# A cross-attention pair on one core: the first part gets a new order of steps and of loads

## The chip, the core and the metric

One Trainium2 chip, one of its cores. The metric is the device time of the program in microseconds (us), median over runs. The program has one launch; everything below happens inside it.

## What is computed

Two cross-attention layers, one after the other, over 32 batches of 112 queries x 320 channels (20 heads of 16) and a context of 375 tokens x 512. Layer 0 attends over the first 371 tokens ("text") and, with a semantic term, over the last 4 ("ip"). Layer 1 attends over four separate sets of tokens, 0-76, 77-80, 81-84 and 85-374, each with key and value weights of its own, and adds the four results.

```python
q = heads(hidden_states @ to_q_w)
h_txt = _sdpa(q, _heads(ehs_txt @ to_k_w), _heads(ehs_txt @ to_v_w))
h_obj = _sdpa(q, _heads(ehs_obj @ to_k_object_w), _heads(ehs_obj @ to_v_object_w))
h_oth = _sdpa(q, _heads(ehs_oth @ to_k_others_w), _heads(ehs_oth @ to_v_others_w))
h_ip = _sdpa(q, _heads(ehs_ip @ to_k_ip_w), _heads(ehs_ip @ to_v_ip_w))
```

## The kernel before

The program has a first part, done once, and then 32 rounds, one a batch, in which each round also prepares the context of the next (steps whose names end in '). The order of steps inside a round is written out by hand (ORDER) and is the same for every engine: each engine runs through the list and does its share of every step, and counting semaphores hold the shares together. The change touches the first part alone.

**What the first part does.** Keys and values of some tokens need other weights than the rest of their tile of 125 tokens, so they are computed ahead for all batches and parked in DRAM:

- *Special tokens*, three sets of 4 tokens a batch (the 4 ip tokens of layer 0, the two sets of 4 of layer 1), 32 x 4 = 128 rows a set: step spT transposes the 128 rows on TensorE (PE), spk and spv multiply them with the set's key and value weights (tiles wsp, shown as w_kip, w_vobj and so on).
- *Packed groups*: the 40 tokens 85-124, which share a tile with tokens of other sets. Three batches are packed into 120 rows, which gives 11 groups (the last has two batches). Step ipT.n transposes group n, ScalarE (ACT) copies the result out as ip_hi and VectorE (DVE) writes the remainder ip_lo; ipk.n and ipv.n are 12 products each (hi x hi, hi x lo, lo x hi over four chunks), evicted to ip_k and ip_v and stored to ip_k_dram and ip_v_dram. Tiles ip_nat, ip_hi, ip_k and so on have two buffers.
- *rnip*, sums of squares of the ip tokens, and then an inverse square root on GpSimd (POOL), which a step called root in the first round waits for (rnip_done).
- *Split weights*: six weights of 640 KB are loaded into w_raw (three buffers) and split into a hi part by ACT (w_hi) and a lo part by DVE (w_lo). WEIGHTS_AT says ahead of which step this happens.

Steps go through three PSUM banks in turn (work): a step's products need the bank of the step three earlier to be emptied. The steps of the first part are the list SPECIALS, then come the steps with ' for batch 0 (cT, v0, k0, G, kT0, ...), which ACT and DVE begin only when all stores to DRAM have landed.

**Who loads.** Every load and store is issued by one queue, SP, in the order in which it is written, and a wait in it holds up everything written behind it. Before, SP issues twelve loads of special tokens, six weights, the context of batch 0 (ctx_nat), three raw weights, the projection weights and biases, then waits to reload w_raw, stores the special keys and values, and then goes through the groups: load group n+2 when ipT.n is through, store k and v of group n. The group tiles ip_nat are the first two of the special tiles (so the trace calls them sp_nat).

Of the kernel before, what the change touches and what calls it, by code (L numbers as in the profile page):

```python
# [36 lines left out]
EC = E // P  # L37
# [37 lines left out]
SPECIALS = [f"{w}{s}" for s in range(len(SPECIAL)) for w in ("spT", "spk", "spv")] + ["rnip"]  # L75
SPECIALS += [f"{w}.{n}" for n in range(IPN) for w in ("ipT", "ipk", "ipv")]
# [34 lines left out]
WEIGHTS_AT = {"ipT.0": (0, RAW), "ipT.3": (RAW, len(SPLIT_WEIGHTS))}  # L111
# [100 lines left out]
def cross_attention(nc, ins, out):  # L212
    with ExitStack() as ctx:
# [43 lines left out]
        with ExitStack() as early:  # L257
            sp_nat = [sb(f"sp_nat{s}", [P, E], stack=early) for s in range(len(SPECIAL))]
            spT = sb("spT", [P, EC, P], stack=early)
            sp_sq = sb("sp_sq", [P, EC, P], stack=early)  # L260
            ones = sb("ones", [P, S], stack=early)
            w_raw = [sb(f"w_raw{n}", [P, EC, C], stack=early) for n in range(RAW)]
            sp_k = [sb(f"sp_k{s}", [P, H, 2, D], F32R, stack=early) for s in range(len(SPECIAL))]
            sp_v = [sb(f"sp_v{s}", [P, C], stack=early) for s in range(len(SPECIAL))]
            with ExitStack() as before_ip:
                wsp = [[sb(f"w_{n}{name}", [P, EC, C], stack=before_ip) for n in "kv"] for _, name in SPECIAL]
            ip_hi = [sb(f"ip_hi{n}", [P, EC, IPB * IPR], F32R, stack=early) for n in range(2)]
            ip_lo = [sb(f"ip_lo{n}", [P, EC, IPB * IPR], F32R, stack=early) for n in range(2)]
            ip_k = [sb(f"ip_k{n}", [IPB * IPR, H, 2, D], F32R, stack=early) for n in range(2)]
            ip_v = [sb(f"ip_v{n}", [IPB * IPR, C], stack=early) for n in range(2)]  # L270
            ip_nat = [t[0:IPB * IPR, :] for t in sp_nat[0:2]]
# [36 lines left out]
        special_in, weights_in, small_in = sem("special_in"), sem("weights_in"), sem("small_in")  # L308
# [34 lines left out]
        N_SPECIAL = (NSP + 2) * len(SPECIAL)  # L343
        N_WEIGHTS = 3 * len(wc)
# [9 lines left out]
        def _(sp):  # L354
# [22 lines left out]
            load_ctx(0)
            raws = list(SPLIT_WEIGHTS.values())
            for n in range(RAW):
                sp.dma_start(w_raw[n][:], ins[raws[n]].rearrange("(e p) c -> p e c", p=P)).then_inc(raw_in[n], 16)  # L380
            for n, name in (("q0", "L0_xattn_W_q"), ("o0", "L0_xattn_W_out"), ("q1", "L1_xattn_to_q_w"), ("o1", "L1_xattn_to_out_w")):
                for k, (c0, rows) in enumerate(KC):
                    sp.dma_start(wc[n][0:rows, k, :], ins[name][c0:c0 + rows, :]).then_inc(weights_in, 16)
            load_x(0)
            for l, name in enumerate(("L0_xattn_b_out", "L1_xattn_to_out_b")):
                sp.dma_start(bias[l][:], ins[name].rearrange("(a c) -> a c", a=1).to_broadcast([S, C])).then_inc(small_in, 16)
            sp.dma_start(smask[:], ins["fside_S_0"].rearrange("(s a) -> s a", a=1)).then_inc(small_in, 16)

            for n in range(RAW, len(raws)):
                sp.wait_ge(w_lo_done, n - RAW + 1)  # L390
                sp.dma_start(w_raw[n % RAW][:], ins[raws[n]].rearrange("(e p) c -> p e c", p=P)).then_inc(raw_in[n], 16)
# [13 lines left out]

            load_ip(0)
            load_ip(1)
            for n in range(IPN):
                rows, r0 = ip_rows(n), n * IPB * IPR
                if n + 2 < IPN:  # L410
                    sp.wait_ge(*banks.full("first", None, f"ipT.{n}"))
                    load_ip(n + 2)
                sp.wait_ge(*banks.emptied("first", None, f"ipk.{n}"))
                sp.dma_start(ip_k_dram[r0:r0 + rows, :], ip_k[n % 2][0:rows, :, :, :].rearrange("p h t d -> p (h t d)").bitcast(F32))\
                    .then_inc(ip_k_stored[n % 2], 16)
                sp.wait_ge(*banks.emptied("first", None, f"ipv.{n}"))
                sp.dma_start(ip_v_dram[r0:r0 + rows, :], ip_v[n % 2][0:rows, :]).then_inc(ip_v_stored[n % 2], 16)
            sp.wait_ge(sp_stored, 2 * len(SPECIAL) * 16)
# [4 lines left out]
            sp.wait_ge(w_lo_done, len(SPLIT_WEIGHTS))  # L423
# [99 lines left out]
        def _(pe):  # L523
# [63 lines left out]
            def special(step):  # L587
                w = work_bank("first", None, step)
                if step == "rnip":
                    pe.wait_ge(sq_done, 1)  # L590
                    pe.wait_ge(ones_made, 1)
                    mm = product(w[0:S, 0:B * NIP], [(ones[:], sp_sq[:, e, :]) for e in range(EC)])
                elif step.startswith("ip"):
                    kind, n = step[:3], int(step[4:])
                    if kind == "ipT":
                        pe.wait_ge(ip_in[n % 2], (n // 2 + 1) * 16)
                        mm = transposes(w, [ip_nat[n % 2][:, e * P:(e + 1) * P] for e in range(EC)])
                    else:
# [5 lines left out]
                else:
                    kind, s = step[:3], int(step[3])
                    if kind == "spT":
                        mm = transposes(w, [sp_nat[s][:, e * P:(e + 1) * P] for e in range(EC)])
# [4 lines left out]
                mm.then_inc(work_full, 1)
# [316 lines left out]
        def _(dve):  # L929
# [9 lines left out]
            def masks():  # L939

                v.memset(V0_flat[:], 0.0)
                v.memset(V1_flat[:], 0.0)
                v.memset(V1to[:], 0.0)
                v.memset(V1x[:], 0.0)
                for tile in (kA0, ctx_hi, ctx_lo):
                    v.memset(tile[:].bitcast(F32), 0.0)
# [5 lines left out]
                v.memset(quad_one[:, QUAD:QUAD + 1], 1.0)  # L952
                v.memset(V0[:, :, :, DEN:DEN + 1], 1.0)
# [237 lines left out]
```

## Time and profile before

| | |
|---|---|
| median of 3 runs | 2991.33 us (2991.25 to 2992.37) |
| the profiled execution | 2994.49 us, of which its trace spans 2992.7 us |
| PE busy in the trace | 2815.9 us (94%) |
| PE busy in the first 136.2 us | 70.69 us |

Times in the trace count from its first instruction; the device time of the same execution holds 1.8 us more around it. PE is TensorE, PEld its weight loads, SPq the queue that issues the DMAs. A DMA share of 1 means that all 16 DMA engines were busy; 0.2 is about three of them.

### The profile page before, as it was taken

The page shows a single profiled execution, that of the slowest core. Times are in us where ns is not written, and L with a number is a line of the kernel's source. Part 1 is how long each engine was busy: PE and PEld are TensorE (multiplying, and loading weights), DVE is VectorE, ACT ScalarE, POOL GpSimd, SP SyncE. Part 2 cuts the span into 40 slices and gives each one's busy share as a digit, 9 for nine tenths or more (in the row PEclk, how much of TensorE's full clock was granted, in tenths as well). Part 3 has the DMA queues.
Part 4 walks back from the last instruction along what each step waited for, and adds up shares of the span by engine and source line. Part 5 has one row for each costly group of instructions (what it writes and reads, how often), then busy time and mean ns, then how long its engine had stood idle before and what let it go on. Part 6 is the DMA issues. An engine that isn't in the chain of part 4 may idle for free.

```text
span 2992.7 us, 83110 instructions
## 1 busy us (share of the span) xinstructions
PE 2815.9 (94%) x35288; PEld 2339.1 (78%) x35288; DVE 1931.6 (65%) x4324; ACT 1425.3 (48%) x3570; POOL 223.0 (7%) x169
## 2 busy tenths in 40 slices
PE   3699999999999999999999999999999999999997
PEld 2678878788878778888777888887888787788885
DVE  2266666676766667666666666666767666676664
ACT  1245544545454544554454555445454545545543
POOL 2000000000000000000000000000000000000000
PEclk8999999999999999999999999999999999999997
DMA  6200000000000000000000000000000000000000
GB/s 190 86 16 20 20 16 8 20 18 20 20 20 8 16 18 20 20 20 19 6 18 18 20 20 20 16 7 20 18 20 20 20 8 15 18 20 20 20 8 3
DMA packets 68664, 68.17 MB, mean 23 GB/s; under 512 B 32140, under 2 KB 51308, under 8 KB 68300
## 3 DMA queue, kind: packets, MB, share of 16 engines
q1 hardware_dynamic: 68300, 62.86, 7.1%
q8 instruction: 285, 4.67, 0.6%
q14 instruction: 79, 0.65, 0.1%
HBM read 51.86 MB, written 10.98 MB: 21 GB/s over the span
## 4 chain that ended last, share of the span: by engine, by line
PE 87%; DVE 7%; ACT 4%; issue 1%; DMA 1%; SPq 0%; DVEq 0%; ACTq 0%
PE work L527 50%; PE work L541 9%; PE scores L696 9%; DVE qB L1061 4%; PE heads_out L733 4%; PE heads_out L715 4%; PE scores L683 4%; PE heads_out L721 3%; PE heads_out L737 2%; PE work L747 2%; ACT V L781 1%; DVE kB L1055 1%; ACT attT L781 1%; DVE part L1112 1%; ACT kA L781 1%
## 5 line engine op out<-in xcount | busy, mean ns | idle before, releaser
L1061 DVE TENSOR_REDUCE qB<-scores 112x4 fp32r<-112x16 f32 (+3 forms) x800 | 577.0, 772 | 88.6 <-PE scores L683 88.5
L881 ACT ACTIVATE prob<-scores 125x448 f32<-125x448 f32 (+1 forms) x960 | 498.1, 555 | 36.5 <-PE scores L696 34.7
L1078 DVE TENSOR_TENSOR quad<-work,quad 125x448 f32<-125x448 f32 (+1 forms) x480 | 299.9, 625 | 190.3 <-PE work L527 163.0
L527 PE MATMUL work<-prob_hi,Gh 125*125 125x448 f32 (+1 forms) x960 | 373.9, 390 | 0.0
L527 PE MATMUL work<-prob_hi,Gl 125*125 125x448 f32 (+1 forms) x960 | 350.3, 365 | 0.0
L1073 DVE SCALAR_TENSOR_TENSOR quad<-prob,prob_hi 125x448 f32<-125x448 f32 (+1 forms) x480 | 296.1, 617 | 29.4 <-ACT prob L881 28.4
L879 ACT ACTIVATE prob_hi<-scores 125x448 fp32r<-125x448 f32 (+1 forms) x480 | 268.4, 559 | 94.4 <-PE scores L696 94.4
L482 POOL TENSOR_TENSOR t_f<-t_sq,minus_half 112x16 f32<-112x16 f32 x64 | 125.2, 1957 | 2415.8 <-DVE t_sq L1086 2415.8
L696 PE MATMUL scores<-qTA,kA 32*125 32x112 f32 (+1 forms) x3840 | 245.1, 284 | 1.6 <-ACT prob L881 1.6
L781 ACT ACTIVATE khl<-work 125x320 fp32r<-125x320 f32 (+1 forms) x192 | 83.8, 437 | 337.3 <-PE work L527 337.3
L696 PEld LDWEIGHTS scores<-qTA,kA 32*125 32x125 f32 (+1 forms) x3840 | 185.9, 184 | 60.5 <-issue 41.8
L696 PE MATMUL scores<-qTB,kB 32*125 32x112 f32 (+1 forms) x3840 | 229.8, 269 | 0.0
L781 ACT ACTIVATE oT<-heads_out 128x112 f32<-128x112 f32 (+1 forms) x320 | 117.3, 366 | 216.2 <-PE heads_out L721 146.2
L527 PEld LDWEIGHTS work<-prob_hi,Gh 125*125 125x125 f32 (+1 forms) x960 | 176.5, 184 | 36.7 <-issue 5.5
L781 ACT ACTIVATE kA<-work 128x375 fp32r<-128x375 f32 x320 | 152.6, 491 | 109.0 <-PE work L541 107.7
L696 PEld LDWEIGHTS scores<-qTB,kB 32*125 32x125 f32 (+1 forms) x3840 | 187.3, 185 | 0.0
L527 PEld LDWEIGHTS work<-prob_hi,Gl 125*125 125x125 f32 (+1 forms) x960 | 177.3, 185 | 12.2
L1004 DVE SCALAR_TENSOR_TENSOR kB<-work,is_hi,row_of 128x375 fp32r<-128x375 f32 x160 | 94.0, 605 | 125.9 <-ACT kA L781 125.4
L683 PE MATMUL scores<-kA,qTA 32*112 32x376 f32 x1280 | 138.8, 420 | 37.6 <-DVE qB L1061 28.5
L541 PE MATMUL work<-ident,khl 125*128 125x125 f32 x960 | 159.3, 280 | 3.5 <-DVE qB L974 0.7
L974 DVE SCALAR_TENSOR_TENSOR khl<-work,khl 125x320 fp32r<-125x320 f32 (+1 forms) x192 | 93.6, 488 | 93.8 <-ACT khl L781 93.8
L683 PEld LDWEIGHTS scores<-kA,qTA 32*112 32x112 f32 x1280 | 61.6, 169 | 110.4 <-issue 99.4
(211 smaller groups left out, 6359.5 us busy)
## 6 DMA issues: line engine op xcount, KB each, us to landing
ctx_nat<-in_ctx SPq DMA_DIRECT2D x32, 750.0 KB
x_nat<-in_x SPq DMA_DIRECT2D x32, 140.0 KB, 8.5
out<-y_out SPq DMA_DIRECT2D x32, 140.0 KB, 2.0
v_bd<-sp_v_dram SPq DMA_DIRECT2D x32, 100.0 KB
khl<-ip_k_dram SPq DMA_DIRECT2D x32, 100.0 KB
ip_k_dram<-ip_k SPq DMA_DIRECT2D x10, 300.0 KB, 2.7
sp_nat<-in_ctx SPq DMA_DIRECT2D x10, 240.0 KB
V<-ip_v_dram SPq DMA_DIRECT2D x32, 50.0 KB
```

Source lines behind the costliest of these rows:

```text
L482: return nc.gpsimd.tensor_tensor(dst, src, minus_half[:].to_broadcast(src.shape), ALU.pow)
L527: mm = nc.tensor.matmul(dst, lhsT, rhs, start=(n == 0), stop=(n == len(pairs) - 1))
L541: mm = nc.tensor.transpose(dst[0:cols, col:col + rows], src, ident[0:rows, 0:rows])
L683: mm = nc.tensor.matmul(scores[0:S, j, 0:TP], qT[layer][0][mine, n, :], kA[layer][mine, n, :], start=True, stop=True)
L696: mm = nc.tensor.matmul(scores[0:rows, j, c * S:(c + 1) * S], keys[layer][mine, n, c * TC:c * TC + rows], qT[layer][half][mine, n, :], sta ...
L715: nc.tensor.matmul(heads_out[j * HROWS:(j + 1) * HROWS, :], V0_flat[0:rows, c, value_columns(0, n * HG + j)], prob[0:rows, n % 2, c, j * S ...
L781: return nc.scalar.activation(dst, src, ACT.Copy, scale=scale)
L879: nc.scalar.activation(prob_hi[0:rows, buf, c, :].rearrange("p (h s) -> p h s", h=HG), src, ACT.Exp)\
L881: nc.scalar.activation(prob[0:rows, buf, c, :].rearrange("p (h s) -> p h s", h=HG), src, ACT.Exp)\
L1061: last = v.tensor_reduce(qB[:, n * HG:(n + 1) * HG, 1, s:s + 1], scores[0:S, 0:HG, t0:t1], AX_X, ALU.max, negate=True)
L1073: v.scalar_tensor_tensor(out=quad[0:rows, n % 2, part, :], in0=prob[0:rows, n % 2, part, :], scalar=2.0, in1=prob_hi[0:rows, n % 2, part, ...
L1078: v.tensor_tensor(quad[0:rows, n % 2, part, :], w[0:rows, 0:GW], quad[0:rows, n % 2, part, :], ALU.mult).then_inc(freed_dve, 1)
```

## The change

SPECIALS is rewritten: the packed groups come first and are pipelined, ipT.n+1 ahead of ipk.n and ipv.n, and the special sets stand between the last four groups. WEIGHTS_AT spreads the splitting of the raw weights over groups 0 and 4 to 7. The group tiles get SBUF of their own, early enough that khl, kA0 and kB0 can reuse it. Each special set has its own semaphore, the products of group 0 wait for their own weight each, and SP's program is written anew. The zeroing of V0, V1, V1to and V1x moves from DVE to POOL, and kA0, ctx_hi and ctx_lo are zeroed in one column only.

```diff
-SPECIALS = [f"{w}{s}" for s in range(len(SPECIAL)) for w in ("spT", "spk", "spv")] + ["rnip"]
-SPECIALS += [f"{w}.{n}" for n in range(IPN) for w in ("ipT", "ipk", "ipv")]
+SPECIALS = ["ipT.0"] + [s for n in range(7) for s in (f"ipT.{n + 1}", f"ipk.{n}", f"ipv.{n}")]
+SPECIALS += ["spT0", "ipT.8", "ipk.7", "ipv.7", "spk0", "spv0", "spT1", "ipT.9", "ipk.8", "ipv.8", "spk1", "spv1", "spT2", "ipT.10",
+             "ipk.9", "ipv.9", "spk2", "spv2", "ipk.10", "ipv.10", "rnip"]
...
-WEIGHTS_AT = {"ipT.0": (0, RAW), "ipT.3": (RAW, len(SPLIT_WEIGHTS))}
+WEIGHTS_AT = {"ipT.0": (0, 2), "ipT.4": (2, 3), "ipT.5": (3, 4), "ipT.6": (4, 5), "ipT.7": (5, 6)}
...
+            load_raw(0)
+            load_ip(0)
+            load_raw(1)
+            load_ip(1)
             for s, names in enumerate((("L0_xattn_W_k_ip", "L0_xattn_W_v_ip"), ("L1_xattn_to_k_object_w", "L1_xattn_to_v_object_w"),
                                        ("L1_xattn_to_k_others_w", "L1_xattn_to_v_others_w"))):
+                t0 = SPECIAL[s][0]
+                sp.dma_start(sp_nat[s][:], ins["ctx_2048"][:, t0:t0 + NSP, :]).then_inc(special_in[s], 16)
                 for i, name in enumerate(names):
+                    sp.dma_start(wsp[s][i][:], ins[name].rearrange("(e p) c -> p e c", p=P)).then_inc(special_in[s], 16)
+            load_raw(2)
+            for n in range(IPN):
+                rows, r0 = ip_rows(n), n * IPB * IPR
+                if n + 2 < IPN:
+                    sp.wait_ge(*banks.full("first", None, f"ipT.{n}"))
+                    load_ip(n + 2)
+                if n == 0:
+                    load_ctx(0)
+                    load_raw(3)
+                    load_weight("q0", "L0_xattn_W_q")
+                elif n == 1:
+                    load_raw(4)
+                    load_weight("q1", "L1_xattn_to_q_w")
+                    load_weight("o0", "L0_xattn_W_out")
+                    load_weight("o1", "L1_xattn_to_out_w")
+                elif n == 2:
+                    load_x(0)
...
+                elif n == 4:
+                    load_raw(5)
+                sp.wait_ge(*banks.emptied("first", None, f"ipk.{n}"))
+                sp.dma_start(ip_k_dram[r0:r0 + rows, :], ip_k[n % 2][0:rows, :, :, :].rearrange("p h t d -> p (h t d)").bitcast(F32))\
+                    .then_inc(ip_k_stored[n % 2], 16)
+                sp.wait_ge(*banks.emptied("first", None, f"ipv.{n}"))
+                sp.dma_start(ip_v_dram[r0:r0 + rows, :], ip_v[n % 2][0:rows, :]).then_inc(ip_v_stored[n % 2], 16)
             for s in range(len(SPECIAL)):
                 sp.wait_ge(*banks.emptied("first", None, f"spk{s}"))
                 sp.dma_start(sp_k_dram[s], sp_k[s][:].rearrange("p h t d -> p (h t d)").bitcast(F32)).then_inc(sp_stored, 16)
                 sp.wait_ge(*banks.emptied("first", None, f"spv{s}"))
                 sp.dma_start(sp_v_dram[s], sp_v[s][:]).then_inc(sp_stored, 16)
...
+            nc.gpsimd.memset(V0_flat[:], 0.0)
+            nc.gpsimd.memset(V1_flat[:], 0.0).then_inc(zeros_made, 1)
...
+                        if n == 0:
+                            pe.wait_ge(w_lo_done, 1 + "kv".index(kind[2]))
...
+                        pe.wait_ge(special_in[s], 48)
...
-            pe.wait_ge(special_in, 16 * N_SPECIAL)
             for step in SPECIALS:
-                if step == "ipT.0":
-                    pe.wait_ge(w_lo_done, 2)
                 special(step)
```

How the rows stand now. The queue SP before, in the middle of the first part: the last raw weights, the stores of the special sets, the first three group loads (called sp_nat here), and the first group stores.

```order
L391 DMA w_raw<-in_L_xattn_to_v_w 128x4x320
L395 DMA sp_k_dram<-sp_k 128x640
L397 DMA sp_v_dram<-sp_v 128x320
L395 DMA sp_k_dram<-sp_k 128x640
L397 DMA sp_v_dram<-sp_v 128x320
L395 DMA sp_k_dram<-sp_k 128x640
L397 DMA sp_v_dram<-sp_v 128x320
L400 DMA sp_nat<-in_ctx 120x1x512 x3
L414 DMA ip_k_dram<-ip_k 120x640
L417 DMA ip_v_dram<-ip_v 120x320
```

SP in the changed kernel, from the last weights of the special sets to the load of group 3 (rows L373 are group loads):

```order
L399 DMA w_voth<-in_L_xattn_to_v_others_w 128x4x320
L384 DMA w_raw<-in_L_xattn_W_k 128x4x320
L373 DMA ip_nat<-in_ctx 120x1x512
L357 DMA ctx_nat<-in_ctx 125x3x512
L384 DMA w_raw<-in_L_xattn_W_v 128x4x320
L387 DMA w_q<-in_L_xattn_W_q 128x2x320
L388 DMA w_q<-in_L_xattn_W_q 64x320
L423 DMA ip_k_dram<-ip_k 120x640
L426 DMA ip_v_dram<-ip_v 120x320
L373 DMA ip_nat<-in_ctx 120x1x512
```

The loads of groups 2 and 3 now stand behind nine weights of 640 KB, and that of group 3 also behind the context of batch 0.

The end of the first part on SP in the changed kernel, the stores of the last two groups, of the special sets, and the first load of the rounds:

```order
L423 DMA ip_k_dram<-ip_k 120x640
L426 DMA ip_v_dram<-ip_v 120x320
L423 DMA ip_k_dram<-ip_k 80x640
L426 DMA ip_v_dram<-ip_v 80x320
L429 DMA sp_k_dram<-sp_k 128x640
L431 DMA sp_v_dram<-sp_v 128x320
L429 DMA sp_k_dram<-sp_k 128x640
L431 DMA sp_v_dram<-sp_v 128x320
L429 DMA sp_k_dram<-sp_k 128x640
L431 DMA sp_v_dram<-sp_v 128x320
L360 DMA khl<-sp_k_dram 4x640
```

Before, the last group's two stores were the last ones, with the load of khl behind them; the six stores of the special sets stood ahead of the groups.

DVE in the changed kernel, at the same place (ip_lo and ip_k of the groups, sp_k of the special sets, then the first steps for batch 0):

```order
L988 SCALAR_TENSOR_TENSOR sp_k<-work,sp_k 128x20x16
L988 SCALAR_TENSOR_TENSOR ip_lo<-work,ip_hi 128x480
L988 SCALAR_TENSOR_TENSOR ip_k<-work,ip_k 120x20x16
L988 SCALAR_TENSOR_TENSOR sp_k<-work,sp_k 128x20x16
L988 SCALAR_TENSOR_TENSOR ip_k<-work,ip_k 120x20x16
L1045 TENSOR_SCALAR rnip<-work 112x128
L1175 MEMSET kA 128x5
L1176 MEMSET attT 64x112
L1177 MEMSET qB 112x640
L988 SCALAR_TENSOR_TENSOR ctx_lo<-work,ctx_hi 128x4x125 x3
```

The special sets' sp_k and rnip, which were DVE's first work behind the masks, are now among its last of the first part, and one small memset (kA) is new ahead of attT.

## Rows read from the trace of the kernel before

**Rows 1.** The page: busy time of the engines.

```profile
PE 2815.9 (94%) x35288; PEld 2339.1 (78%) x35288; DVE 1931.6 (65%) x4324; ACT 1425.3 (48%) x3570; POOL 223.0 (7%) x169
```

**Rows 2.** Windows, first part: us, busy of each engine, clock, DMA share, GB/s.

```profile
0.00:136.20 136.20, 70.69 (x388) 61.89 (x388) 34.68 (x66) 28.88 (x51) 22.44 (x10) 0.90 0.51 151
```

**Rows 3.** Chain of waits in order of time: start us, us, what.

```profile
11.97 10.73 DMA w_voth<-in_L_xattn_to_v_others_w
...
33.87 4.56 PE work L527 x16
...
55.02 7.21 DMA sp_nat<-in_ctx
...
64.91 5.47 PE work L527 x24
...
77.97 3.75 PE work L527 x24
```

**Rows 4.** Timeline, one group: start us, us, engine line; idle before and its releaser.

```profile
75.88 0.57 PE L541 MATMUL work<-ident,sp_nat 120*128 120x120 f32 x4
...
76.90 0.72 SPq L400 DMA_DIRECT2D sp_nat<-in_ctx  x1
...
77.97 0.38 PE L527 MATMUL work<-w_k1ip_hi,ip_hi 128*120 128x320 f32 x1 [1.51 <-DVE ip_lo L974]
...
81.55 0.57 PE L541 MATMUL work<-ident,sp_nat 120*128 120x120 f32 x4
...
94.89 0.72 SPq L400 DMA_DIRECT2D sp_nat<-in_ctx  x1
```

**Rows 5.** Windows, by what the DMA engines carried.

```profile
12.00:21.00 9.00, 0.00 (x0) 0.00 (x0) 2.20 (x19) 0.00 (x0) 0.00 (x0) 1.00 1.07 367
22.00:29.00 7.00, 4.99 (x12) 3.22 (x13) 0.00 (x0) 1.09 (x2) 0.00 (x0) 1.00 1.10 221
55.00:58.00 3.00, 0.00 (x0) 0.00 (x0) 0.00 (x0) 0.00 (x0) 3.00 (x1) 0.50 1.04 403
96.50:97.40 0.90, 0.90 (x8) 0.90 (x8) 0.00 (x0) 0.00 (x0) 0.00 (x0) 1.00 0.02 7
97.50:99.50 2.00, 2.00 (x15) 2.00 (x15) 0.49 (x1) 0.44 (x1) 0.00 (x0) 1.00 0.20 77
180.00:183.50 3.50, 3.50 (x38) 2.81 (x36) 2.79 (x6) 2.58 (x7) 0.00 (x0) 1.00 0.33 128
```

**Rows 6.** DMA issues of the first part: count, KB each, median us to landing.

```profile
ip_v_dram<-ip_v SPq DMA_DIRECT2D x10, 150.0 KB, 2.3
...
sp_nat<-in_ctx SPq DMA_DIRECT2D x12, 64.0 KB, 2.2
...
w_raw<-in_L_xattn_to_k_ip_w SPq DMA_DIRECT2D x1, 640.0 KB, 19.1
```

**Rows 7.** Timeline, what else is moved, and the end of the first part.

```profile
1.09 1.18 DVE L941 MEMSET V<- 125x1350 f32 x1 [1.09 <-PEq L1181]
...
44.01 1.04 PE L527 MATMUL work<-sp_sq,ones 128*112 128x128 f32 x8
...
45.70 20.74 POOL L482 TENSOR_TENSOR rnip<-rnip,minus_half 112x128 f32<-112x128 f32 x1
...
48.77 1.48 DVE L974 SCALAR_TENSOR_TENSOR w_k_lo<-w_raw,w_k_hi 128x1280 fp32r<-128x1280 f32 x1
...
50.69 0.51 SPq L395 DMA_DIRECT2D sp_k_dram<-sp_k  x1
...
54.02 0.95 SPq L397 DMA_DIRECT2D sp_v_dram<-sp_v  x1
...
133.72 0.44 ACT L781 ACTIVATE ip_v<-work 120x320 f32<-120x320 f32 x1 [1.32 <-PE work L527]
...
136.23 0.15 DVE L1161 MEMSET attT<- 64x112 f32 x1 [3.23 <-DMA ip_v_dram<-ip_v]
...
200.72 2.90 POOL L482 TENSOR_TENSOR t_f<-t_sq,minus_half 112x16 f32<-112x16 f32 x1 [134.29 <-DVE t_sq L1086]
```

More of the change, by code:

```diff
@@ L239, in cross_attention @@
         ctx_lo = sb("ctx_lo", [P, EC, TP], F32R)
+        with ExitStack() as ip_stage:
+            ip_nat = [sb(f"ip_nat{n}", [IPB * IPR, E], stack=ip_stage) for n in range(2)]
+            ip_hi = [sb(f"ip_hi{n}", [P, EC, IPB * IPR], F32R, stack=ip_stage) for n in range(2)]
+            ip_lo = [sb(f"ip_lo{n}", [P, EC, IPB * IPR], F32R, stack=ip_stage) for n in range(2)]
+            ip_k = [sb(f"ip_k{n}", [IPB * IPR, H, 2, D], F32R, stack=ip_stage) for n in range(2)]
+            ip_v = [sb(f"ip_v{n}", [IPB * IPR, C], stack=ip_stage) for n in range(2)]
         khl = sb("khl", [TC, NC, H, 2, D], F32R)
@@ L264, in cross_attention @@
             sp_v = [sb(f"sp_v{s}", [P, C], stack=early) for s in range(len(SPECIAL))]
[L265 to L271, printed above, removed]
+            wsp = [[sb(f"w_{n}{name}", [P, EC, C], stack=early) for n in "kv"] for _, name in SPECIAL]
         qA = sb("qA", [S, H, 2, D], F32R)
@@ L307, in cross_attention @@
         banks = WorkBanks(SPECIALS + AHEAD, ORDER, LAST, work_full, {"act": freed_act, "dve": freed_dve})
-        special_in, weights_in, small_in = sem("special_in"), sem("weights_in"), sem("small_in")
+        special_in = [sem(f"special{s}_in") for s in range(len(SPECIAL))]
+        weights_in, small_in, zeros_made = sem("weights_in"), sem("small_in"), sem("zeros_made")
         raw_in = [sem(f"raw{n}_in") for n in range(len(SPLIT_WEIGHTS))]
@@ L341, in cross_attention @@
         chain = Chain(sem("chain"), CHAIN_FIRST, CHAIN_BATCH)
-        N_SPECIAL = (NSP + 2) * len(SPECIAL)
-        N_WEIGHTS = 3 * len(wc)
+        N_WEIGHTS = 2 * len(wc)
         N_SMALL = 3
@@ L368, in load_x, with load_ip @@
                 sp.dma_start(x_nat[:], ins["x"][b, :, :]).then_inc(x_in.sem, 16)
-            for s, (t0, name) in enumerate(SPECIAL):
-                for n in range(NSP):
-                    sp.dma_start(sp_nat[s][n:P:NSP, :], ins["ctx_2048"][:, t0 + n, :]).then_inc(special_in, 16)
+            def load_ip(n):
+                b0, b1 = n * IPB, min((n + 1) * IPB, B)
+                sp.dma_start(ip_nat[n % 2][0:(b1 - b0) * IPR, :], ins["ctx_2048"][b0:b1, IP0:TC, :]).then_inc(ip_in[n % 2], 16)
@@ new lines, in ip_rows, with load_raw, load_weight @@
+            def ip_rows(n):
+                return (min((n + 1) * IPB, B) - n * IPB) * IPR
+            def load_raw(n):
+                if n >= RAW:
+                    sp.wait_ge(w_lo_done, n - RAW + 1)
+                name = list(SPLIT_WEIGHTS.values())[n]
+                sp.dma_start(w_raw[n % RAW][:], ins[name].rearrange("(e p) c -> p e c", p=P)).then_inc(raw_in[n], 16)
+            def load_weight(n, name):
+                sp.dma_start(wc[n][:, 0:2, :], ins[name][0:2 * P, :].rearrange("(k p) c -> p k c", p=P)).then_inc(weights_in, 16)
+                sp.dma_start(wc[n][0:KC[2][1], 2, :], ins[name][2 * P:C, :]).then_inc(weights_in, 16)
@@ L377, in _ @@
[L377 to L391, printed above, removed]
+                    sp.dma_start(wsp[s][i][:], ins[name].rearrange("(e p) c -> p e c", p=P)).then_inc(special_in[s], 16)
@@ new lines, in _ @@
+            load_raw(2)
[15 more added lines that the diff above has]
+                    load_x(0)
+                    for l, name in enumerate(("L0_xattn_b_out", "L1_xattn_to_out_b")):
+                        sp.dma_start(bias[l][:], ins[name].rearrange("(a c) -> a c", a=1).to_broadcast([S, C])).then_inc(small_in, 16)
+                    sp.dma_start(smask[:], ins["fside_S_0"].rearrange("(s a) -> s a", a=1)).then_inc(small_in, 16)
+                elif n == 4:
[5 more added lines that the diff above has]
+                sp.dma_start(ip_v_dram[r0:r0 + rows, :], ip_v[n % 2][0:rows, :]).then_inc(ip_v_stored[n % 2], 16)
@@ L397, in _ @@
                 sp.dma_start(sp_v_dram[s], sp_v[s][:]).then_inc(sp_stored, 16)
-            def load_ip(n):
-                b0, b1 = n * IPB, min((n + 1) * IPB, B)
-                sp.dma_start(ip_nat[n % 2][0:(b1 - b0) * IPR, :], ins["ctx_2048"][b0:b1, IP0:TC, :]).then_inc(ip_in[n % 2], 16)
-            def ip_rows(n):
-                return (min((n + 1) * IPB, B) - n * IPB) * IPR
[L406 to L417, printed above, removed]
             sp.wait_ge(sp_stored, 2 * len(SPECIAL) * 16)
@@ L475, in _ @@
                                     pattern=[[-1, P]], channel_multiplier=1).then_inc(ident_made, 1)
+            nc.gpsimd.memset(V0_flat[:], 0.0)
+            nc.gpsimd.memset(V1_flat[:], 0.0).then_inc(zeros_made, 1)
             nc.gpsimd.memset(ones[:], 1.0).then_inc(ones_made, 1)
+            nc.gpsimd.memset(V1to[:], 0.0)
+            nc.gpsimd.memset(V1x[:], 0.0).then_inc(zeros_made, 1)
             nc.gpsimd.memset(minus_half[:], -0.5).then_inc(half_made, 1)
@@ L939, in masks @@
             def masks():
[L941 to L946, printed above, removed]
+                for tile in (ctx_hi, ctx_lo):
+                    v.memset(tile[:, :, T:TP].bitcast(F32), 0.0)
                 v.memset(seg_rows[:], 0.0)
@@ L952, in masks @@
                 v.memset(quad_one[:, QUAD:QUAD + 1], 1.0)
+                dve.wait_ge(zeros_made, 2)
                 v.memset(V0[:, :, :, DEN:DEN + 1], 1.0)
@@ L1160, in _ @@
                 dve.wait_ge(ip_v_stored[n], (IPN + 1 - n) // 2 * 16)
+            v.memset(kA0[:, :, T:TP].bitcast(F32), 0.0)
             v.memset(attT[KC[2][1]:P, 2, :], 0.0)
```

2 lines of the change are left out of this document (removed).

## The prediction

> **What bounds the kernel now.** I read the page first: PE is busy 94% of the span [rows 1], so the 32 rounds are PE's and what the change can give must come from where PE is not busy. The window over the first 136.2 us shows that place: PE worked 70.69 us of them, so 65.5 us were idle, and the 16 DMA engines together had 0.51 of their time in use [rows 2]. The first round's work for batch 0 begins on DVE at 136.23, released by the last store [rows 7]. The chain of waits then says what the idle time was. PE first waits until the sixth special weight has landed at 22.7, then runs the special sets, then waits again, behind the reloaded raw weights, the special stores and the first group's load, which lands at 62.2 [rows 3]. From there a group follows the next every 5.67 us (81.55 less 75.88), of which 4.32 are PE's (0.57 transposes, 3.75 products [rows 3, 4]) and the rest is the wait for ip_hi and ip_lo between ipT and ipk, 1.51 us by its row [rows 4]. So three things cost: the load of everything before the first step, the gap to the groups, and the wait in each group.
>
> **What the change removes.** All three, as written. PE's own work in the first part doesn't shrink: 11 groups x 4.32 is 47.5, three special sets x (0.6 + 4.56) is 15.5, rnip 1.04 [rows 3, 7], together 64 us, less a little for the smaller last group. If PE could run it without a wait the first part would end near 75. What stops that is the loads, and the sum goes by them.
>
> **The rate of a group load.** With only a group load in flight the share is 0.20 of the DMA engines and 77 GB/s [rows 5]: three of 16 engines work, and 240 KB (246 kB) take 3.2 us. Full-width loads of weights run at 367 GB/s with all engines busy, 1.8 us for 640 KB; the context of a batch alone at 0.33 and 128 GB/s, that is on about five engines, 6.0 us for 750 KB [rows 5]. The Trainium skill, "DMA: Bandwidth & Descriptors", section "Why a DMA increments its semaphore by 16 and not by 1", says why: a load runs on the largest number of engines up to 16 that divides the slowest dimension of both sides. By it a group of three batches gets three and the context's 125 partitions five; the two shares agree. The Trainium skill, same page, section "Specifications", gives about 27 GiB/s an engine, by which a group load takes an estimated 2.8 us and the sum gets some 2.5 us shorter. The sum keeps the rows.
>
> Three DMA engines, then, carry all group loads beside a share of everything else, and a group load that stands behind wide ones in the queue waits for all of them. That loads wait so is in the trace: the first raw weight, queued behind six weights and the context, took 19.1 us to land [rows 6].
>
> **Step by step.** T(n) is the time at which PE starts ipT.n.
>
> *T(2).* The changed order puts the load of group 2 behind nine weights, three special tiles of 256 KB and the first two groups. Data flow from about 2.5 (first issue, and a first load that landed in 2.2 us [rows 6]). On the three engines: 9 x 1.8 = 16.1, 3 x 0.7 = 2.1, 3 x 3.2 = 9.6; T(2) = 30.5. ipT.0, ipT.1 and the products of group 0 are through before. That holds if narrow and wide loads don't disturb each other. The trace has one stretch where they lie beside each other, the context beside the raw weights: all engines busy, yet 221 GB/s in place of 367 [rows 5], 1.66 times slower. If the first two group loads, the weight between them and the third's neighbours go at that pace, add 2 x 2.1 + 1.2 + 2.1 = 7.5: T(2) = 38.0.
>
> *T(3).* Behind group 2 stand the context (6.0, disturbed 10.0), a raw weight (1.8), W_q (400 KB, 1.1), the first group's stores (450 KB at 403 GB/s [rows 5], 1.1) and the load itself (3.2): 13.2, or 17.2. T(3) = 43.7 to 55.2.
>
> *T(4).* A raw weight, three projection weights, two stores, the load: 1.8 + 3.3 + 1.1 + 3.2 = 9.4. T(4) = 53.1 to 64.6.
>
> *T(5) to T(8).* The backlog is gone, and pipelining shows a loop of its own. SP issues load n+2 only after it has stored ipv.n-1. So from T(m-2): transposes and products 4.32, to the load's issue 1.02 (76.90 less 75.88 [rows 4]), to its landing 5.7 (issue at 94.89; the engines still carry 7 GB/s up to 97.4, then 3.2 us of data to 100.6 [rows 4, 5]). T(m) = T(m-2) + 11.0, two groups in 11.0, or 5.5 each against 5.67 now. The pipeline takes the DVE wait away and puts a load in its place: per group it gives 0.15, not 1.35. T(8) = T(4) + 22.1; if PE is slower behind the long waits (24 products took 5.47 instead of 3.75 behind such a wait [rows 3]), 1.5 more.
>
> *T(8) to the end.* The special sets lie here, and PE's work covers the loads: twice (0.57 + 3.75 + 4.56 + 0.6) = 19.0, then 0.57 + 3.75 + 4.56 + 3.75 + 1.04 = 13.7. Together 32.7.
>
> *The tail.* Behind ipv.10 SP stores ip_v and now the six special stores, issued from 50.69 to 54.97 before, 4.3 us [rows 7]. DVE's first step for batch 0 waits for all of them. From the end of ipv.10: 0.5 to the store, 0.3, 4.3, less 0.95 and plus 2.3 for the last one to land [rows 6, 7], 6.5; without rnip's 1.04 that PE does meanwhile 5.5. Before it was about 2.5 (ip_v's copy begins at 133.72, the memset at 136.23). So this is a new wait of 4 us, with PE queued behind DVE's ctx_lo.
>
> Sum for the time at which DVE begins batch 0, now 136.2: 53.1 + 22.1 + 32.7 + 5.5 = 113.4 undisturbed, 64.6 + 23.6 + 38.2 = 126.4 disturbed. The gain is 22.8 or 9.8. The nearest row to a group load beside weights is the disturbed one, with the same source tensor and the same weights, so I stay nearer to it: 122, a gain of 14. The rest of the program is the same list of steps. 2994.49 - 14 = 2980.5 for a profiled execution; the median of the runs lies 3.2 below that execution, so **2977 us**, and the forecast's own range is 2968 to 2982.
>
> **Costed at nothing, and under what cover.** The splits of the later raw weights move between groups 3 to 6: 1.5 us of DVE each [rows 7], behind a copy of ACT, under PE's products of the group before and the wait for the load (5.5 us a group); uncovered, 6 us and the copies. The zeroing that DVE loses is about 8450 columns, 7.4 us at the 1.18 us for 1350 [rows 7]; it now runs on POOL or not at all, while the first loads are under way, and what the path waits for is T(2); uncovered, the part on POOL (3562 columns) costs 3.1. The inverse root of rnip, 20.74 us on POOL, moves from 45.70 to behind the first part; POOL's next work of round 0 was at 200.72, 64 us after DVE's start [rows 7], so 43 us are spare. Fewer issues (three special loads for twelve, eight projection loads for twelve) shorten SP's time, which isn't the limit. DVE's kA memset of five columns adds about 0.1.
>
> **Rivals.** *A, PE is the bound.* If group loads ran at full width, or were not held up behind the weights, everything would go at 367 GB/s: 7.4 MB to T(2) gives 22.7, then 2.1 MB and stores a group, T(4) = 36.4, then 4.32 a group, T(8) = 53.7, end 91.9: a gain of 44, 2947. For it speaks that all engines were at 367 GB/s from 12 to 21; against it 0.20 with a group load alone [rows 5]. The Trainium skill, same page, section "Queues, rings and completion order", has each engine take its descriptors in ring order, which speaks against A too; the 19.1 us landing agrees with it. Chance 0.08.
>
> *B, nothing comes of it.* The end lies at T(4) + 60.3 and the gain is 75.9 - T(4). It is under 0.2% (6 us, about what a measurement of this kernel can tell from no change) when T(4) lies between 70 and 82, that is when the loads up to there, 50.6 us undisturbed, are slowed 1.33 to 1.57 times throughout. Near 2991. Chance 0.08.
>
> *C, slower.* One mechanism: narrow loads beside wide ones slow every load, and there is now always a narrow one in flight up to T(4). From 1.57 times it decides. At the full 1.66 of the row T(4) = 86.5, the end 147, 11 us later than now: 3002. Against it: most of the queue up to T(2) is wide loads alone, and the three engines stand idle for nobody. Chance 0.06.
>
> **Chances.** Forecast (a gain of 6 to 30 us) 0.78, A 0.08, B 0.08, C 0.06. Faster by over 0.2%: 0.86; within: 0.08; slower: 0.06. The range 2957 to 2986 holds the forecast with both ends of the unknown disturbance, and leaves A's far end, B and C outside.
>
> **What would show it.** In the changed trace: PE starting ipT.0 before 15; long idle stretches of PE ahead of ipT.2, ipT.3 and ipT.4, released by loads of ip_nat, at 30 to 38, 44 to 55 and 53 to 65; then groups every 5.5 us on average, unevenly, still waiting for ip_nat and no longer for ip_lo; no waits from T(8) on; six special stores at the end with DVE waiting for the last; DVE's memset of attT at 113 to 127. It is wrong if PE waits nowhere for ip_nat (A), or if the loads take their time at 221 GB/s up to ipT.4 (B, C).

## The result, and the profile after

The changed kernel takes 2977.12 us (median of 5 runs, 2974.09 to 2979.52) against 2991.34 before (5 runs, 2991.25 to 2993.44): a ratio of 0.9950, 95% interval 0.9938 to 0.9961, so faster by 14.2 us, 0.5%, with an interval that lies below 1. The profiled execution took 2979.52, 14.97 less than before. The runs spread over 5.4 us where those of before spread over 2.2.

The page's busy line and the windows of the first part answer to [rows 1, 2]. Columns of a window: us, busy of PE, PEld, DVE, ACT and POOL, PE's granted clock, share of the 16 DMA engines, GB/s.

```profile
PE 2816.6 (95%) x35288; PEld 2342.1 (79%) x35288; DVE 1924.2 (65%) x4320; ACT 1425.2 (48%) x3570; POOL 226.3 (8%) x173
```

```profile
0.00:121.20 121.20, 70.67 (x388) 64.73 (x388) 27.24 (x62) 30.26 (x53) 10.00 (x14) 0.87 0.56 170
24.00:33.70 9.70, 0.00 (x0) 0.01 (x1) 0.00 (x0) 0.00 (x0) 0.00 (x0) 0.60 0.60 180
72.70:76.90 4.20, 4.20 (x20) 4.20 (x21) 0.94 (x2) 1.01 (x2) 0.00 (x0) 0.62 0.20 75
85.40:115.60 30.20, 30.20 (x174) 26.29 (x175) 5.42 (x10) 8.82 (x19) 0.00 (x0) 1.00 0.24 69
```

PE does the same 70.7 us of work, now in 121.2 us instead of 136.2; 50.5 us are idle instead of 65.5. In these two executions all the gain is here: DVE starts batch 0 at 121.28 instead of 136.23, 14.95 earlier. The second window lies in the longest wait: no compute engine works, yet only 0.60 of the DMA engines do. The third and fourth, behind ipT.6 and ipT.8, are used further down.

The timeline of PE, the transposes ipT.0 to ipT.8, each with the wait ahead of it:

```profile
9.68 1.03 PE L558 MATMUL work<-ident,ip_nat 120*128 120x120 f32 x4 [9.68 <-DMA ip_nat<-in_ctx]
15.64 1.06 PE L558 MATMUL work<-ident,ip_nat 120*128 120x120 f32 x4 [4.93 <-DMA ip_nat<-in_ctx]
33.72 1.03 PE L558 MATMUL work<-ident,ip_nat 120*128 120x120 f32 x4 [12.39 <-DMA ip_nat<-in_ctx]
49.22 1.03 PE L558 MATMUL work<-ident,ip_nat 120*128 120x120 f32 x4 [8.73 <-DMA ip_nat<-in_ctx]
59.09 0.60 PE L558 MATMUL work<-ident,ip_nat 120*128 120x120 f32 x4 [3.94 <-DMA ip_nat<-in_ctx]
64.59 0.57 PE L558 MATMUL work<-ident,ip_nat 120*128 120x120 f32 x4
72.68 0.60 PE L558 MATMUL work<-ident,ip_nat 120*128 120x120 f32 x4 [4.00 <-DMA ip_nat<-in_ctx]
78.83 0.60 PE L558 MATMUL work<-ident,ip_nat 120*128 120x120 f32 x4 [0.50 <-DMA ip_nat<-in_ctx]
85.39 0.60 PE L558 MATMUL work<-ident,ip_nat 120*128 120x120 f32 x4 [2.02 <-DMA ip_nat<-in_ctx]
```

Up to rnip PE's waits are all of one kind, loads of ip_nat, 46.2 us in 8 waits; the other 4.3 us of its idle time lie in the tail behind rnip. The 1.51 us wait for ip_lo in each group [rows 4] is gone. The chain of waits from ipT.4 to the end answers to [rows 3, 7]:

```profile
59.70 5.06 PE work L544 x24
...
69.72 8.97 DMA ip_nat<-in_ctx
...
79.19 6.06 DMA ip_nat<-in_ctx
...
86.00 7.83 PE work L544 x40
...
115.62 0.30 DVE rnip L1045
115.93 0.06 SPq L429
...
118.30 2.65 DMA sp_v_dram<-sp_v
...
121.28 0.15 DVE attT L1176
```

Up to ipT.8 it is loads, then PE without a gap, and at the end the special stores: 5.66 us from rnip to attT.

### The profile page after: what moved, and what is told of

Read it like the earlier page. It is cut to its first block, busy times and chain, and to the rows that moved or that the text cites. A ratio compares the mean times of both kernels' runs of the same rounds, so it can differ in the third digit from the quotient of the medians.

```text
span 2977.7 us, 83101 instructions
## 1 busy us (share of the span) xinstructions
PE 2816.6 (95%) x35288; PEld 2342.1 (79%) x35288; DVE 1924.2 (65%) x4320; ACT 1425.2 (48%) x3570; POOL 226.3 (8%) x173
## 4 chain that ended last, share of the span: by engine, by line
PE 88%; DVE 5%; ACT 3%; DMA 2%; issue 1%; SPq 1%; DVEq 0%; ACTq 0%
PE work L544 51%; PE work L558 9%; PE scores L716 9%; PE heads_out L753 4%; PE heads_out L735 4%; PE scores L703 4%; PE heads_out L741 3%; DVE qB L1075 3%; PE heads_out L757 2%; PE work L767 2%; DMA ip_nat<-in_ctx 2%; ACT V L798 1%; DVE kB L1069 1%; ACT attT L798 1%; DVE part L1126 1%
```

## The experiments

T(n) is again the start of ipT.n; "the loop" is the time from T(4) to T(8); attT is DVE's first memset of that name, the start of batch 0. Each kernel is the changed one with one edit (e7 and e11 join several), in 4 to 11 runs; "ratio" is to the kernel before, measured beside it.

**The changed kernel again (e12).**

> The changed kernel again, unaltered, beside the other three on the same chip: 2974 to 2980.

Beside e9, e10 and e11 the unaltered kernel gave 2979.02 us (ratio 0.9957, 0.9945 to 0.9970), so 2977 to 2979 is its level. Its profiled execution differs from the first one behind ipT.8:

```profile
86.12 0.60 PE L558 MATMUL work<-ident,ip_nat 120*128 120x120 f32 x4 [2.33 <-DMA ip_nat<-in_ctx]
```

```profile
86.10:96.00 9.90, 9.88 (x45) 8.59 (x46) 1.64 (x3) 1.88 (x4) 0.00 (x0) 0.83 0.29 83
```

PE's granted clock was 0.83 in these 9.9 us, where the first execution had 1.00, and T(8) to rnip took 31.75 us instead of 30.2. Its attT came at 123.52, yet the whole took 1.5 us less, as the rounds behind it vary too. So a difference of about 2 us in one stretch of one trace, or in a median, shows nothing by itself.

**Loads by batch (e1).**

```diff
-sp.dma_start(ip_nat[n % 2][0:(b1 - b0) * IPR, :], ins["ctx_2048"][b0:b1, IP0:TC, :]).then_inc(ip_in[n % 2], 16)
+for b in range(b0, b1):
+    r0 = (b - b0) * IPR
+    sp.dma_start(ip_nat[n % 2][r0:r0 + IPR, :], ins["ctx_2048"][b, IP0:TC, :]).then_inc(ip_in[n % 2], 16)
...
```

PE waits for all loads of its group, as before.

> Each group's tokens are loaded by three transfers of 40 rows (one a batch) in place of one of 120. If few DMA engines per group load are what PE waits for, these loads spread over more than three engines, a lone one takes about 1 us of data instead of 3.2, and what stands before group 2 passes at the pace of the wide loads: ipT.2 starts near 25 (now 33.7), ipT.4 near 45 (59.1), the waits in the loop shrink by about 2 us a load, DVE's attT memset falls from 121.3 to about 101 to 108, median about 2957 to 2964. Rival, the order of the one queue and the sum of its bytes are the bound, whatever the width of a load: ipT.2 and ipT.4 stay within 2 us, median 2975 to 2979. Rival, three issues for one on SP cost more than they bring: later than 121, median above 2980.

Measured 2959.02 us, ratio 0.9887 (0.9873 to 0.9900). T(2), T(4), and the window of the longest wait:

```profile
26.20 1.03 PE L560 MATMUL work<-ident,ip_nat 120*128 120x120 f32 x4 [9.54 <-DMA ip_nat<-in_ctx]
48.38 0.60 PE L560 MATMUL work<-ident,ip_nat 120*128 120x120 f32 x4 [1.74 <-DMA ip_nat<-in_ctx]
```

```profile
20.00:26.20 6.20, 0.00 (x1) 0.04 (x1) 0.00 (x0) 0.00 (x0) 0.00 (x0) 0.60 1.02 300
```

The same bytes in the same order, in three issues for one, and ahead of group 2 all DMA engines work at 300 GB/s where the changed kernel had 0.60 of them and 180. T(2) is 7.5 us earlier, T(4) 10.7, the loop takes 19.0 instead of 26.3, and attT comes at 103.2. The few engines per group load are shown to be worth 18 us. Both rivals fail: with the order and the bytes unchanged T(2) and T(4) moved, and SP's extra issues cost less than they bring. The Trainium skill, "DMA: Bandwidth & Descriptors", section "Why a DMA increments its semaphore by 16 and not by 1", would give a load of 40 rows ten engines; no stretch here shows one alone.

**The context later (e2).** load_ctx(0) and W_q go to n == 7, the other projection weights to n == 8.

```diff
 if n == 0:
-    load_ctx(0)
     load_raw(3)
-    load_weight("q0", "L0_xattn_W_q")
...
+elif n == 7:
+    load_ctx(0)
+    load_weight("q0", "L0_xattn_W_q")
```

> The loads of the first batch's context and of the four projection weights go behind the loads of groups 9 and 10; raw weights stay. If group 3's load waits for what stands before it in the queue: ipT.3 starts near 42 (now 49.2: without 6 to 10 us of context and 1.1 of a weight, but behind ipT.2 plus one loop), ipT.4 near 47 (59.1), DVE's attT memset near 110 (121.3), median about 2966. Rival, the sum of bytes is the bound: the same bytes only move, ipT.8 and the end stay within 2 us, median 2975 to 2979. Rival, the context now comes too late for its transposes right behind the first part: PE waits for ctx_nat there and the gain is given back.

Measured 2965.70 us, ratio 0.9911 (0.9897 to 0.9924):

```profile
39.67 0.60 PE L560 MATMUL work<-ident,ip_nat 120*128 120x120 f32 x4 [0.43 <-DMA ip_nat<-in_ctx]
46.70 0.76 PE L560 MATMUL work<-ident,ip_nat 120*128 120x120 f32 x4 [2.92 <-DMA ip_nat<-in_ctx]
```

T(2) stays at 33.73, T(3) and T(4) come 9.6 and 12.4 earlier, and the loop behind them takes 26.2 as before. PE waits nowhere for ctx_nat, so both rivals fail. (attT, at 110.47, is 10.8 earlier and not 12.4: T(8) to rnip took 31.9 here, as in e12.) So a group waits for what stands ahead of its load, not for a sum of bytes.

**Loads ahead of stores (e3).** store_ip is the lines that wait for and store a group's ip_k and ip_v; the last group's follow the loop over n.

```diff
     load_ip(n + 2)
+if n:
+    store_ip(n - 1)
```

> SP issues the load of group n+2 before the stores of group n-1 instead of behind them. If the loop is load to transposes, products, store, next load: the issue comes 0.9 us after ipT.n starts instead of 5.1 to 6.5, so ipT.n+2 starts some 7 to 9 us after ipT.n instead of 12.7 to 13.6, ipT.8 near 76 to 79 (now 85.4), DVE's attT memset near 112 to 115 (121.3), median about 2968 to 2971. Rival, the loads have a rate of their own in this stretch and SP's waits for the stores hide under it: ipT.8 stays within 1.5 us of 85.4, median 2975 to 2979. Rival, DVE's splits of the raw weights hold the loop: the same, with PE waiting for ip_hi or ip_lo.

Measured 2970.66 us, ratio 0.9930 (0.9917 to 0.9942). T(4) is 58.71; T(6) to T(8):

```profile
68.60 0.60 PE L563 MATMUL work<-ident,ip_nat 120*128 120x120 f32 x4 [0.25 <-DVE ip_k L993]
74.72 0.60 PE L563 MATMUL work<-ident,ip_nat 120*128 120x120 f32 x4 [2.00 <-DMA ip_nat<-in_ctx]
80.65 0.58 PE L563 MATMUL work<-ident,ip_nat 120*128 120x120 f32 x4
```

The loop falls from 26.3 to 21.9, attT to 116.51: SP's wait for the stores was in the loop. It falls by less than expected (ipT.8 at 80.65, not 76 to 79): group 7's load, issued at 65.74 right behind raw weight 5, took 8.85 to land.

**Special stores early (e4).** The six stores are issued in iterations 8 to 10.

```diff
+if n >= 8:
+    s = n - 8
+    sp.wait_ge(*banks.emptied("first", None, f"spk{s}"))
+    sp.dma_start(sp_k_dram[s], ...)
...
```

> The six special stores are issued among the stores of groups 8 to 10 instead of behind them. If they are the new wait at the end: from the end of rnip to DVE's attT memset 2 to 2.5 us instead of 5.7, the memset near 117.5 to 118 (now 121.3), median about 2973.5. Rival, DVE's start is not what PE's first work for batch 0 waits for: the memset moves, but PE's start of that work and the median do not (2976 to 2978).

Measured 2973.25 us, ratio 0.9933 (0.9921 to 0.9945):

```profile
117.99 0.29 DVE L1046 TENSOR_SCALAR rnip<-work 112x128 f32<-112x128 f32 x1 [1.60 <-PE work L545]
119.61 0.06 DVE L1176 MEMSET kA<- 128x5 f32 x1 [1.33 <-DMA ip_v_dram<-ip_v]
```

The tail is 1.75 instead of 5.66 and waits for ip_v's store; the new wait of 4 us is shown. (ipT.8 was 2.4 later in this execution, so attT moved by only 1.5.)

**Splits late (e5), PE kept busy (e9).** Two attempts on the excess of the loop over the 22.1 us forecast. e5 also moves the load of raw weight 5 from n == 4 to n == 8.

```diff
-WEIGHTS_AT = {"ipT.0": (0, 2), "ipT.4": (2, 3), "ipT.5": (3, 4), "ipT.6": (4, 5), "ipT.7": (5, 6)}
+WEIGHTS_AT = {"ipT.0": (0, 2), "ipT.8": (2, 4), "ipT.9": (4, 5), "ipT.10": (5, 6)}
```

> The splits of raw weights 2 to 5 are moved from groups 4 to 7 to groups 8 to 10, and the load of raw weight 5 from iteration 4 to 8. If the loop between ipT.4 and ipT.8 was longer than worked out because raw weight 5 lies beside the load of group 6 (it landed 7.06 us after its issue, not 5.7) and because the splits stand ahead of ip_lo and ip_k on DVE: ipT.4 to ipT.8 takes 23.5 to 25 us (now 26.3), nothing is given back behind ipT.8, DVE's attT memset near 119 to 120 (121.3), median 2974.5 to 2976. Rival, PE's half-speed stretch behind each wait is all of the excess: 26 to 27 us, median 2976 to 2978.5. Rival, the splits crowd DVE and ACT among groups 8 to 10 and the end comes later: median above 2979.

```diff
 if kind == "ipT":
+    for _ in range({4: 12, 6: 24, 8: 12}.get(n, 0)):
+        nc.tensor.matmul(heads_bank[:, 0:C], w_hi["k1ip"][:, 0, 0:P], w_hi["k1ip"][:, 0, :], start=True, stop=True)
```

> Ahead of its wait for ip_nat PE runs products nobody reads: 12 before ipT.4, 24 before ipT.6, 12 before ipT.8, fewer than fill the wait; they are added work, and every output stays. If the excess of the loop is PE at half its clock behind a wait (24 products in 5.06 us in place of 3.5): the granted clock stays at 1.00 through groups 4 and 6, ipT.4 to ipT.8 takes 23 to 24.5 us (now 26.3), attT memset 118 to 119.5 (121.3), median 2974 to 2976. Rival, the landing of the loads is the excess: 26 to 27 us, median 2976.5 to 2979.

e5: 2979.56 us, ratio 0.9962 (0.9948 to 0.9976), the level of the unaltered kernel. The loop takes 26.0, the length that its first rival named, but that doesn't show slow products to be all of the excess: with raw weight 5 gone from beside it, the load of group 6 still took 6.68 us from issue to ipT.6, instead of 7.06. T(8) to rnip takes 32.3; the unaltered kernel in e12 took 31.75, so the splits crowd the groups they were moved to by about 0.5 us at most. e9: 2976.94 us, ratio 0.9949 (0.9935 to 0.9962), 2.1 below e12; the loop takes 27.6. Group 6 at full clock and what followed in e9:

```profile
72.70:76.90 4.20, 4.12 (x28) 3.85 (x28) 1.15 (x2) 1.05 (x3) 0.00 (x0) 1.00 0.20 77
```

```profile
69.58 9.12 DMA ip_nat<-in_ctx
78.84 0.60 PE L558 MATMUL work<-ident,ip_nat 120*128 120x120 f32 x4 [2.02 <-DMA ip_nat<-in_ctx]
79.44 5.06 PE work L544 x24
...
84.69 2.00 PE L614 MATMUL heads_out<-w_k1ip_hi 128*128 128x320 f32 x12
86.53 0.57 PE L558 MATMUL work<-ident,ip_nat 120*128 120x120 f32 x4
```

The added products did keep the clock through group 6 (not through group 4, which had 0.69), and load 8 was issued 5.0 after ipT.6 instead of 6.5. But then ipT.7 waited for its own load, which doesn't depend on that, and about half of group 7's products ran at the lower clock in its place. The 27.6 can't be held against 26.3 as it is: the 12 products added ahead of ipT.8 filled no wait, since ipT.8 begins right behind them without one, and they put 1.84 us on the path. Without them the loop would take an estimated 25.8 at the shortest. So loads of even and of odd groups are two chains of about one length, and shortening the one gained 0.5 us at most.

**Steps serial (e6, e10).** e6 undoes the pipelining alone (the first pair of lines); e10 also takes the splits out of the loop (the second pair) and moves the load of raw weight 5 as e5 does.

```diff
-SPECIALS = ["ipT.0"] + [s for n in range(7) for s in (f"ipT.{n + 1}", f"ipk.{n}", f"ipv.{n}")]
+SPECIALS = [s for n in range(8) for s in (f"ipT.{n}", f"ipk.{n}", f"ipv.{n}")]
...
-WEIGHTS_AT = {"ipT.0": (0, 2), "ipT.4": (2, 3), "ipT.5": (3, 4), "ipT.6": (4, 5), "ipT.7": (5, 6)}
+WEIGHTS_AT = {"ipT.0": (0, 2), "spv0": (2, 3), "spv1": (3, 4), "spv2": (4, 6)}
```

> Pipelining alone is undone: ipT.n, ipk.n, ipv.n stand next to each other for every group, with the loads, the place of the special sets and all else as in the changed kernel. If loads bound the groups, ipT.2 to ipT.4 start as now (33.7, 49.2, 59.1, each within 2 us), the loop is 24 to 28 us (now 26.3), since SP gets to issue the next load sooner, and only the last three groups show the 1.5 us wait between ipT and ipk: attT memset 121 to 126, median 2977 to 2982. Rival, the pipelining is what the change gained by (11 groups times 1.51 us): memset near 136, median near 2992.

> The serial order of run e6, with the splits of raw weights 2 to 5 taken out of groups 4 to 7 and put under the special sets' products, and the load of raw weight 5 behind that of group 10. If pipelining pays because it covers the splits: without them the serial loop from ipT.4 to ipT.8 takes 23 to 25 us (34.8 in e6, 26.3 with pipelining), the waits ahead of ipk are 1.5 us again in place of 2.8 to 3.5, median 2976 to 2980. Rival, pipelining pays by the 1.5 us of each group: the loop stays at 30 us or more, median 2984 or above.

e6: 2986.63 us, ratio 0.9983 (0.9974 to 0.9992), between its two expectations. T(2) to T(4) are 34.2, 49.8 and 59.5, so the loads are untouched; the loop takes 34.8. The waits ahead of ipk in groups 5 and 6 of e6, and below them the wait ahead of ipk in group 4 of e10, with ipT.5 behind it:

```profile
69.27 0.38 PE L544 MATMUL work<-w_k1ip_hi,ip_hi 128*120 128x320 f32 x1 [2.81 <-DVE ip_lo L988]
78.42 0.38 PE L544 MATMUL work<-w_k1ip_hi,ip_hi 128*120 128x320 f32 x1 [3.46 <-DVE ip_lo L988]
```

```profile
60.95 0.38 PE L544 MATMUL work<-w_k1ip_hi,ip_hi 128*120 128x320 f32 x1 [1.51 <-DVE ip_lo L988]
...
64.53 0.57 PE L558 MATMUL work<-ident,ip_nat 120*128 120x120 f32 x4
```

e10: 2974.45 us, ratio 0.9942 (0.9930 to 0.9955), and 4.6 us less than the changed kernel beside it. Without the splits groups 4 to 6 follow each other every 5.68 us, no load is waited for there, and the loop takes 25.1, less than with pipelining, whether the splits lie in the loop (26.3) or not (26.0 in e5).

**Sets late (e8).** Set s is loaded behind load_ip(n + 2) at n = 3 + s.

```diff
     load_ip(n + 2)
+if n in (3, 4, 5):
+    load_set(n - 3)
```

> The nine loads of the special sets go from ahead of group 2 to behind the loads of groups 5, 6 and 7, one set each; nothing else is changed. If what stands ahead of it in the queue is what a group's load waits for: ipT.2 starts at 18 to 22 (now 33.7), ipT.4 at 44 to 47 (59.1), and part is given back where the sets now lie, ipT.8 at 74 to 78 (85.4), attT memset near 110 to 114, median 2966 to 2970. Rival, the sum of bytes up to ipT.8 is the bound, in whatever order: ipT.8 stays at 84 to 87, median 2975 to 2979. Rival, PE waits for a special set and the gain is given back in full.

Measured 2972.81 us, ratio 0.9937 (0.9925 to 0.9950). T(2), T(4) and T(8):

```profile
21.29 0.57 PE L562 MATMUL work<-ident,ip_nat 120*128 120x120 f32 x4
46.40 0.61 PE L562 MATMUL work<-ident,ip_nat 120*128 120x120 f32 x4 [3.86 <-DMA ip_nat<-in_ctx]
82.32 0.60 PE L562 MATMUL work<-ident,ip_nat 120*128 120x120 f32 x4 [1.74 <-DMA ip_nat<-in_ctx]
```

T(2) and T(4) fell as expected, 12.4 and 12.7; T(8) missed (82.3, not 74 to 78): the loop took 35.9, so 9.6 of the 12.7 was given back where the sets now lie.

**Together (e7, e11).** e7 is e1 to e4 in one kernel; e11 adds e8.

> All four edits together: loads by batch, the context and the projection weights behind the loads of groups 9 and 10, loads ahead of stores, special stores early. If each removes a wait of its own: ipT.2 near 26 (as with loads by batch alone), ipT.4 near 37, ipT.8 near 55 to 58 since PE at about 4.3 to 4.9 us a group is then the bound, 30 us to the end of rnip, 2 for the tail: attT memset 86 to 92, median 2942 to 2949. Rival, the four take away the same wait: no better than loads by batch alone, 2957 to 2961. Rival, the context now lies ahead of the load of group 10 and PE waits for it: about 6 us more, 2949 to 2955.

> The four edits of e7 and the special sets behind the loads of groups 5 to 7, as in e8. PE's last long wait was for group 2's load at 26.2. If that goes, ipT.2 starts at 15 to 18 and PE does a group in 4.0 to 4.6 us from there, ipT.8 at 43 to 49, attT memset at 75 to 81, median 2930 to 2936. Rival, as in e8 most is given back where the sets now lie: median 2938 to 2942.

e7 takes 2940.51 us, ratio 0.9830 (0.9817 to 0.9844), 50.9 us less than before, slightly better than expected, and the fastest with e11. T(2) and T(8), and the window between T(2) and rnip:

```profile
26.23 1.03 PE L568 MATMUL work<-ident,ip_nat 120*128 120x120 f32 x4 [7.98 <-DMA ip_nat<-in_ctx]
...
53.67 0.58 PE L568 MATMUL work<-ident,ip_nat 120*128 120x120 f32 x4
```

```profile
26.20:83.90 57.70, 56.93 (x347) 52.65 (x348) 17.63 (x27) 22.66 (x43) 1.35 (x1) 0.95 0.70 214
```

From ipT.2 on PE works 56.93 of 57.70 us: rival A's case, and what is left is the 8 us wait for group 2. e11 takes 2940.21 us, ratio 0.9830 (0.9816 to 0.9843): ipT.2 starts at 18.38, but ipT.6 and ipT.7 wait 3.96 and 3.22 behind the sets, ipT.8 starts at 54.47, and all of it is given back, as its rival had it.

## Why the prediction held, and where its steps did not

The forecast was 2977 us by way of DVE starting batch 0 at 122; it was 2977.12 and 121.28 (123.52 in e12). The steps, by the chain:

- **T(2) to T(4)**: 33.7, 49.2 and 59.1, within 30.5 to 38.0, 43.7 to 55.2 and 53.1 to 64.6. The step from T(2) to T(3) was 15.5 (13.2 or 17.2), the next 9.9 (9.4). Three engines carrying the queue (e1) in its order (e2, e8) is the mechanism, so A failed by what it turned on, and B and C did not come: the loads up to T(4) took about 1.12 times their undisturbed sum (59.1 less 2.5 for 50.6), not 1.66.
- **T(4) to T(8) missed**: 26.3, where the step gave 22.1, or 23.6 with slow PE. The two terms were too small. From ipT to the next load's issue it was 6.5, not 5.34 (65.62 less 59.09), since about half of the 24 products behind each long wait ran at the lower clock (5.06 us behind ipT.4; clock 0.62 behind ipT.6); and the loads landed after 7.06 and 6.20 (72.68 less 65.62, 85.39 less 79.19), not 5.7. The prediction charged the slow products once, 1.5, for a stretch that has two such waits. Twice 11.0 plus 2.55 and 1.7 is the 26.3. That the loop runs over SP's stores is shown by e3, and that it falls away in the serial order by e10. By these rows 2.4 us of the excess lie in the issue and 1.9 in the landing; what it would bring to remove either stays open, as e9 and e5 shortened the loop by 0.5 and 0.3 at most. The two issues of loads on SP:

```profile
65.62 0.73 SPq L373 DMA_DIRECT2D ip_nat<-in_ctx  x1
...
79.19 0.73 SPq L373 DMA_DIRECT2D ip_nat<-in_ctx  x1
```

- **T(8) to the end of PE missed the other way**: 30.2, not 32.7. Without waits inside and at clock 1.00, 24 and 16 products took 7.83, where the sum had 3.75 and 4.56, two numbers read behind waits, and transposes 0.43 of the 0.6. In e12, at 0.83 in the first third, the same stretch took 31.75.
- **The tail**: 5.66 from rnip, 5.5 predicted; e4 takes 3.9 of it away.
- **Pipelining "gives 0.15" a group**: it gave less. Groups 4 to 7 took 6.57 each (26.3 / 4) against 5.67 before, and e10 without it is faster. In the changed kernel it pays all the same, by what had been costed at nothing: it covers the splits. Without it they lie between ipT and ipk and cost 8.5 us in the loop (e6). "Splits cost nothing" held under one of the two covers named, PE's products of the group before, which the serial order doesn't have; the other, the wait for the load, was hardly there in e6 (0.46 us ahead of ipT.5, none ahead of ipT.6 and ipT.7).
- **A fourth cost of the kernel before, not in the prediction's list of three**: there too the order was serial, and the splits of three raw weights stood ahead of ip_lo in group 3. The wait for ip_lo was 6.26 us instead of 1.51, and the group took 12.3 (81.55 to 93.86 from ipT to ipT) instead of 5.67. The change covers these splits; the sum, which goes by the loads, holds without this. The wait before:

```profile
88.38 0.59 PE L527 MATMUL work<-w_k1ip_hi,ip_hi 128*120 128x320 f32 x1 [6.26 <-DVE ip_lo L974]
```

- **The root of rnip** ran from 116.06 to 136.80 and POOL was next needed at 186.91: spare, as said.

So the mechanism held, and the total is as close as it is by luck: the loop came 4.2 us longer than the sum (2.7 with its slow products), the end of PE 2.5 shorter, and the two offset each other.

## What to carry to other kernels

Ask of a small load how many DMA engines it runs on before asking where it stands in the queue: cutting it by batch was worth more than the reordering itself. A two-buffer loop should issue its next load ahead of the stores of the last item. Ask of each single edit whether it removes a wait or moves it on, and test edits together: e1 to e4 gave 18, 11, 6 and 4 us against 2977 alone, some 40 in sum, and 36.6 together, so most of these waits were separate ones; e8 alone gained 12.4 at T(2) and gave 9.6 back in the loop, and on top of the four it gave nothing. Before moving work such as the splits, look for what covers it now and what will then.

## What the runs showed of the hardware

In one queue a load that keeps few engines busy slows what follows it: 0.60 of the engines and 180 GB/s in the stretch ahead of group 2, 1.02 and 300 when the same bytes are cut by batch. TensorE's granted clock is 0.62 (a mix of its levels, 1.2 and 2.4 GHz) in the 4.2 us behind a wait of 4.0 us and 1.00 there when products nobody reads fill the wait (e9); the 24 products take 5.06 at the one and about 3.5 at the other. Behind the shorter wait ahead of ipT.8 both came: 1.00 after 2.02 us in the first execution, 0.83 over 9.9 us after 2.33 us in e12.
